# Lead-in of a hyperbolic attention stage: operands of the first two sequences on VectorE, key stacks cleared by ScalarE

### What does this kernel compute?

```python
importance = sigmoid(x @ Wimp.T + bimp); spikes = importance > spike_threshold
alpha = sigmoid(x @ Walpha.T + balpha)
q, k, v = split(x @ Wqkv.T + bqkv)                     # (B, H, T, D)
scores_euclid = einsum('bhtd,bhsd->bhts', q, k) / sqrt(D)
qn, kn = safe * q / norm(q), safe * k / norm(k)        # safe = 1.5 * sigmoid(qk_scale)
q_hyp, k_hyp = expmap0(qn), expmap0(kn)                # sinh(n) * u / n, and sqrt(1 + |space|^2)
mdot = maximum(q_hyp0 * k_hyp0 - q_hyp1 @ k_hyp1, 1 + 1e-6)
scores_hyper = -arccosh(mdot)**2 / curv_k
scores = (1 - alpha) * scores_euclid + alpha * scores_hyper
y = (softmax(where(causal, scores, -inf)) * spike_mask) @ v
x = x + y @ Wout.T + bout
```

### What does the change do?

- GpSimd no longer clears the key stacks. ScalarE does, by a copy of the identity scaled by 0.0: the first two at the very start and after the first transpose is copied, the third and fourth after `inverse_roots(0, 0)` and after the last "s" job. The queue of SyncE waits for the stack that a bounce fills, not for all; TensorE no longer waits for any clearing.
- The operands of sequences 0 and 1 (pieces 1 to 5 and 1 to 4) are made on VectorE, later ones on GpSimd as before. The function is the same, with the engine as an argument.
- The order of the first jobs is x, f, f of sequence 0, s(0), then x, f, f of sequence 1, then s(1). Pieces 2 to 5 of sequence 0 come after the projections of sequence 1. GpSimd's splits stand ahead of and behind `x_normalise(2, 0)`.
- The first group of row statistics covers three sequences, not two. The reciprocal root of the others (a power on GpSimd) moves from ahead of the first unit to unit 3 of the first sequence.

```diff
-        early, late = [("x", 0), ("f", 0), ("f", 1)], [("s", 0), ("s", 1)]
+        early = [("x", 0), ("f", 0), ("f", 1)]
+        first_jobs = [(*at, 0) for at in early] + [("s", 0, 0)] + [(*at, 1) for at in early] + [("s", 1, 0)]
...
+        EARLY, LATER = slice(0, 3 * TT), slice(3 * TT, NT + 2 * PAD)
...
             def _(sp):
-                sp.wait_ge(zeroed, 5)
                 def bounce(j, kind):
+                    if j < 2:
+                        sp.wait_ge(stack_zeroed, 2 * j + kind + 1)
...
             def _(pool):
-                moments_pool(pool, g, st, tiles=FIRST)
+                moments_pool(pool, g, st, tiles=EARLY)
...
                 x_normalise(1, 1)
                 for i in range(2):
-                    for k in range(2):
-                        nc.gpsimd.memset(kst[i][k][:, :, :, :], 0.0).then_inc(zeroed, 1)
...
                 pool.wait_ge(setup, 17)
-                for piece in range(1, 6):
-                    front_operands(0, 0, piece)
-                for k in range(2):
-                    split_parts(0, 0, k)
-                for piece in range(1, 5):
-                    front_operands(1, 1, piece)
-                moments_pool(pool, g, st, 1, LATER)
-                moments_done(pool, st, 1)
-
+                split_parts(0, 0, 0)
                 x_normalise(2, 0)
+                split_parts(0, 0, 1)
...
                         hold(b, u)
+                        if (b, u) == (0, 3):
+                            moments_pool(pool, g, st, 1, LATER)
+                            moments_done(pool, st, 1)
...
             def _(pe):
-                pe.wait_ge(zeroed, 9)
...
             def _(act):
+                def zero_stack(i, k):
+                    out = kst[i][k][:, :, :, :].rearrange("p e c t -> p (e c t)").rearrange("p (n q) -> p n q", q=P)
+                    nc.scalar.activation(out, g.ident[0:KROWS, :].unsqueeze(1).broadcast_to([KROWS, 4 * T * NPAIR // (2 * P), P]),
+                                         ACT.Copy, scale=0.0).then_inc(stack_zeroed, 1)
+
+                zero_stack(0, 0)
...
                 for n, (kind, k, j) in enumerate(jobs.first):
                     read(kind, k, j, j, n)
-                    if (kind, k) == ("f", 1):
-                        sigmoid_exp(j, j)
-                        inverse_roots(j, 0)
-                        if j == 0:
-                            inverse_roots(j, 1)
+                    if (kind, k, j) == ("x", 0, 0):
+                        zero_stack(0, 1)
+                    if (kind, k, j) == ("f", 1, 0):
+                        sigmoid_exp(0, 0)
+                        inverse_roots(0, 0)
+                        zero_stack(1, 0)
+                    if (kind, k, j) == ("f", 1, 1):
+                        inverse_roots(0, 1)
+                    if (kind, k, j) == ("s", 1, 0):
+                        zero_stack(1, 1)
+                        sigmoid_exp(1, 1)
+                        inverse_roots(1, 0)
...
             def _(dve):
                 for n, (kind, k, j) in enumerate(jobs.first):
                     read(kind, k, j, j, n)
-                    if (kind, k) == ("f", 1):
-                        norms(j, j)
-                        gates(j)
-
-                halves_vector(dve, g, st, g.X, LATER)
+                    if (kind, k, j) == ("f", 1, 0):
+                        norms(0, 0)
+                        gates(0)
+                        front_operands(dve, v_, 0, 0, 1)
+                    if (kind, k, j) == ("f", 1, 1):
+                        for piece in range(2, 6):
+                            front_operands(dve, v_, 0, 0, piece)
+                    if (kind, k, j) == ("s", 1, 0):
+                        norms(1, 1)
+                        gates(1)
+                        for piece in range(1, 5):
+                            front_operands(dve, v_, 1, 1, piece)
+
+                halves_vector(dve, g, st, g.X, LATER, 6)
```

More of the change, by code:

```diff
@@ L1301, in hyperbolic_attention_stage @@
         w_in, setup, zeroed = sem("weights_in"), sem("setup"), sem("zeroed")
+        stack_zeroed = sem("key_stack_zeroed")
         centred, xs_ready, m_ready, m_read = sem("centred"), sem("xs_ready"), sem("job_ready"), sem("job_read")
@@ L1322, in hyperbolic_attention_stage @@
                      (7, 0, "w", 1, -1), (7, 2, "o", 1, -1)],
-                    before_first(early + late, 1) + [(kind, k, 1) for kind, k in early])
+                    first_jobs)
         def after_front(j, kind, k):
@@ L1363, in hyperbolic_attention_stage, with by_dim, per_pair, front_operands @@
         STEPS = STEPS_S + 5
+        EARLY, LATER = slice(0, 3 * TT), slice(3 * TT, NT + 2 * PAD)
+        def by_dim(x):
+            return x.rearrange("p (k d c) -> p k d c", d=8, c=NPAIR)
+        def per_pair(x, k):
+            return x.rearrange("p (k c) -> p k c", c=NPAIR).unsqueeze(2).broadcast_to([P, k, 8, NPAIR])
+        def front_operands(eng, lib, j, par, piece):
+            f = F[par]
+            fl = lambda x: x[:, :, :].rearrange("p t k -> p (t k)")
+            space = squares[1]
+            first = sq[:, :, :].rearrange("p t (k d c) -> p (t k) d c", d=8, c=NPAIR)[:, :, 0]
+            of_first = lambda x: x[:, :, :].rearrange("p t (k c) -> p (t k) c", c=NPAIR)
+            c = Chain(eng, front, j * STEPS + (0, 0, STEPS_A, STEPS_R, STEPS_Z, STEPS_S)[piece])
+            def refine(i):
+                x, y_, a = squares[i][:, :, :], roots[i][:, :, :], work[i][:, :, :]
+                eng.wait_ge(roots_ready, 2 * j + i + 1)
+                c(lib.tensor_tensor(a, y_, y_, ALU.mult))
+                c(lib.tensor_tensor(a, a, x, ALU.mult))
+                c(lib.tensor_scalar(a, a, -0.5, 1.5, ALU.mult, ALU.add))
+                c(lib.tensor_tensor(y_, y_, a, ALU.mult))
+            if piece == 1:
+                eng.wait_ge(norms_ready, 5 * j + 5)
+                sal = SA[:, bass.ds(j * TT, TT), :]
+                c(lib.tensor_scalar(alpha[:, :, 0:H], alpha[:, :, 0:H], 1.0, 1e-25, ALU.min, ALU.max))
+                c(lib.tensor_tensor(sal, alpha[:, :, 0:H],
+                                   curv[:, :].unsqueeze(1).broadcast_to([P, TT, H]), ALU.mult))
+                c(lib.tensor_scalar(odds[:, :, :], sg[:, :, 0:H], 1e25, 0.0, ALU.min, ALU.max))
+                c(lib.tensor_tensor(odds[:, :, :], odds[:, :, :],
+                                   perodds[:, :].unsqueeze(1).broadcast_to([P, TT, H]), ALU.mult))
+                for t in range(TT):
+                    ins = lib.tensor_tensor(by_dim(ops[:, t, 0, :]), by_dim(f[:, t, 0:P]),
+                                     per_pair(odds[:, t, :], 2), ALU.mult)
+                c(ins)
+                c(lib.tensor_scalar(squares[0][:, :, :], n2[:, :, :], -MASKED, 1e-24, ALU.min, ALU.max))
+                done = STEPS_A
+            elif piece == 2:
+                refine(0)
+                c(lib.tensor_tensor(rn[:, :, :], roots[0][:, :, :], signed[:, :, :].rearrange("p s h -> p (s h)").unsqueeze(1)
+                                   .broadcast_to([P, TT, 2 * H]), ALU.mult))
+                c(lib.tensor_tensor(fl(rn2), fl(rn), fl(rn), ALU.mult))
+                done = STEPS_R
+            elif piece == 3:
+                c(lib.tensor_tensor(of_first(space), of_first(n2), first, ALU.subtract))
+                c(lib.tensor_tensor(of_first(z), of_first(space), first, ALU.subtract))
+                c(lib.tensor_tensor(fl(z), fl(z), fl(rn2), ALU.mult))
+                c(lib.tensor_tensor(fl(space), fl(space), fl(rn2), ALU.mult))
+                c(lib.tensor_scalar(fl(z), fl(z), -MASKED, 1e-8, ALU.min, ALU.max))
+                c(lib.tensor_scalar(fl(gz), fl(z), C[NSERIES], C[NSERIES - 1], ALU.mult, ALU.add))
+                c(lib.tensor_tensor(fl(gz), fl(gz), fl(z), ALU.mult))
+                for k in range(NSERIES - 2, NSERIES - 4, -1):
+                    c(lib.tensor_scalar(fl(gz), fl(gz), C[k], 1.0, ALU.add, ALU.mult))
+                    c(lib.tensor_tensor(fl(gz), fl(gz), fl(z), ALU.mult))
+                done = STEPS_Z
+            elif piece == 4:
+                for k in range(NSERIES - 4, 0, -1):
+                    c(lib.tensor_scalar(fl(gz), fl(gz), C[k], 1.0, ALU.add, ALU.mult))
+                    c(lib.tensor_tensor(fl(gz), fl(gz), fl(z), ALU.mult))
+                c(lib.tensor_scalar(fl(gz), fl(gz), C[0], 1.0, ALU.add, ALU.mult))
+                c(lib.tensor_tensor(fl(rn), fl(rn), fl(gz), ALU.mult))
+                c(lib.tensor_tensor(fl(gz), fl(gz), fl(gz), ALU.mult))
+                c(lib.tensor_tensor(fl(space), fl(space), fl(gz), ALU.mult))
+                c(lib.tensor_scalar(fl(space), fl(space), 1.0, 1.0, ALU.add, ALU.mult))
+                for t in range(TT):
+                    ins = lib.tensor_tensor(by_dim(ops[:, t, 1:3, :].rearrange("p s n -> p (s n)")),
+                                           by_dim(f[:, t, 0:2 * P]), per_pair(rn[:, t, :], 4), ALU.mult)
+                c(ins)
+                done = STEPS_S
```

(28 more changed lines are left out.)

### What did one profiled run look like?

How to read it: one execution, slowest core, us unless ns; L and a number is a source line. 1 busy time by engine, 2 the same in 40 slices (tenths; PEclk the granted TensorE clock), 3 DMA queues, 4 the chain that set the end, 5 groups by cost and what they waited for, 6 DMA issues and landing times. The chain is left out here.

```text
span 3463.6 us, 66790 instructions
## 1 busy us (share of the span) xinstructions
PE 2719.6 (79%) x21298; PEld 1690.0 (49%) x21298; DVE 2339.5 (68%) x5667; ACT 1825.5 (53%) x4163; POOL 1796.9 (52%) x2679
## 2 busy tenths in 40 slices
PE   1666666665788798588678879979999999758877
PEld 0344444443344465244334446557777776624446
DVE  4788888885677488466367748866666665646655
ACT  0788888894466311255346631134445544625546
POOL 5677777776443110555544311055555555855547
PEclk9977877776799899699779989989999999869989
DMA  2222222221333000333133300010000000034310
GB/s 58 54 51 51 53 56 52 52 49 26 74 71 66 23 1 4 74 76 75 26 75 71 67 23 1 1 44 1 0 0 0 0 0 1 15 62 79 76 30 25
DMA packets 136043, 135.16 MB, mean 39 GB/s; under 512 B 25232, under 2 KB 114128, under 8 KB 135504
## 3 DMA queue, kind: packets, MB, share of 16 engines
q1 hardware_dynamic: 135760, 131.65, 17.5%
HBM read 90.14 MB, written 39.85 MB: 38 GB/s over the span
## 5 line engine op out<-in xcount | busy, mean ns | idle before, releaser
L754 DVE TENSOR_REDUCE s_negmax<-s_S 128x4 f32<-128x1024 f32 (+1 forms) x512 | 550.5, 1087 | 287.5 <-PE s_S L637 144.4
L688 ACT ACTIVATE s_probsT<-s_S 128x1024 f32<-128x1024 f32 (+1 forms) x512 | 466.3, 917 | 344.1 <-PE s_S L651 341.4
L957 POOL TENSOR_TENSOR s_probs<-s_probs,s_rinv 128x512 f32<-128x512 f32 (+1 forms) x128 | 188.2, 1471 | 250.1 <-DVE s_rinv L1211 247.5
L1100 ACT ACTIVATE s_probs<-s_S,s_negmax 128x256 f32<-128x256 f32 (+1 forms) x512 | 209.1, 433 | 147.4 <-DVE s_negmax L1201 147.4
L526 POOL TENSOR_SCALAR_AFFINE_SELECT s_probsT<-s_probsT 128x512 f32<-128x512 f32 x256 | 162.0, 637 | 235.9 <-ACT s_probsT L688 233.4
L224 POOL TENSOR_TENSOR rstd<-rstd,neghalf 128x8 f32<-128x8 f32 (+3 forms) x36 | 76.5, 2125 | 393.4 <-DVE rstd L206 343.3
L1750 ACT ACTIVATE s_probs<-s_probs,s_shift,s_SA 128x256 f32<-128x256 f32 (+1 forms) x512 | 236.9, 537 | 0.0
L651 PE MATMUL s_S<-s_qst,s_kst 51*128 51x256 bf16 (+1 forms) x2048 | 189.1, 266 | 58.0 <-DVE s_negmax L754 29.1
L2081 PE MATMUL s_Y<-s_w,s_hid 128*128 128x512 f32 x512 | 230.3, 592 | 0.0
L630 PE MATMUL s_S<-s_kst,s_qst 48*128 48x256 bf16 (+1 forms) x2048 | 196.5, 274 | 28.2 <-DMA s_kst<-scratch 21.4
L1201 DVE TENSOR_REDUCE s_negmax<-s_S 128x4 f32<-128x512 f32 (+1 forms) x128 | 122.4, 956 | 132.7 <-PE s_S L1043 129.6
(11 more groups left out here) (333 smaller groups left out, 7493.6 us busy)
## 6 DMA issues: line engine op xcount, KB each, us to landing
scratch<-s_parts SPq DMA_DIRECT2D x192, 192.0 KB, 2.3
s_kst<-scratch SPq DMA_DIRECT2D x1152, 32.0 KB
s_qst<-scratch SPq DMA_DIRECT2D x768, 32.0 KB
s_qst<-scratch SPq DMA_DIRECT2D x192, 64.0 KB
X<-x SPq DMA_DIRECT2D x4, 512.0 KB, 6.3
s_qst<-s_mT SPq DMA_DIRECT2D x128, 12.0 KB
s_w<-moe_w SPq DMA_DIRECT2D x2, 1024.0 KB, 5.5
out<-X SPq DMA_DIRECT2D x4, 512.0 KB, 5.4
```

What stands on the lines that cost most here:

```text
L688: nc.scalar.activation(probsT[:, p % PRING, :, 0:n], scores_view("e", p)[:, :, 0:n], ACT.Exp).then_inc(exp_done, 1)
L754: v_.tensor_reduce(out=negmax[:, j % 2, t, :, 2 * c4:2 * c4 + 2], in_=view, axis=AX, op=ALU.max, negate=True).then_inc(max_ready, 1)
L957: nc.gpsimd.tensor_tensor(pr, pr, rinv[:, r, :].unsqueeze(2).broadcast_to([P, HC, nk]), ALU.mult).then_inc(norm_done, 1)
L1100: ins = nc.scalar.activation(probs[:, r, h, 0:keys(u) * P], v[:, h // 2, h % 2, :], ACT.Exp, bias=negmax[:, r, h:h + 1], accum_out=rowsum[ ...
```

### How fast was the old version?

| | us |
|---|---|
| median of 3 runs | 3465.54 (3464.23 to 3467.48) |
| the profiled execution's own time | 3465.3 |
| its span | 3463.6 |
| busy PE / DVE / ACT / POOL over the span | 2719.6 / 2339.5 / 1825.5 / 1796.9 |
| busy from 20 to 30 us, PE / DVE / ACT / POOL | 0.00 / 9.76 / 0.00 / 10.00 |
| busy from 160 to 200 us, PE / DVE / ACT / POOL | 27.54 / 34.46 / 35.01 / 30.59 |

### What was predicted before the run?

One chain in the hyperbolic stage's lead-in, the first sequence's key stack, was taken as the bound, not engine load. First scores 18 us sooner less 1 us gave 17 us gain: 3448.5 us, range 3441 to 3458.

### Did it help?

Change in run time: -0.43%.

The changed kernel takes 3448.93 us, the median of 5 runs (3444.98 to 3458.02), against 3466.84 us before (5 runs). The ratio is 0.9957, with a 95% interval of 0.9945 to 0.9968: 17.9 us less. The profiled execution took 3458.02 us and is the slowest of the five, so it shows only 7.3 us less span than the one of before (3463.6). Where the other 10 us went is read further down.

What follows compares the result with a forecast made beforehand.

Steps and rivals of the forecast that it cites:

- 18 us at the first scores: End of the hyperbolic stage's lead-in: first scores near 66 us instead of 83.86, 18 us sooner.
- all sequences queue behind the first one's key stack: Lead-in of the hyperbolic stage: all sixteen sequences wait on one chain, which binds the kernel, not any engine's load.
- VectorE's next job: After the second sequence's operands and 30 tiles of statistics: near 76 us, against 94.91 before, 19 us sooner.
- VectorE steps of 3 to 3.4 us during the clearing: Set-up before the change: small VectorE operations take this long while GpSimd clears, so the set-up ends near 32 us.
- the set-up: VectorE's small operations at the start of the lead-in: end near 21 us instead of near 32.
- ScalarE's clearing: Clearing of a key stack ahead of ScalarE's next copy: about 4 us, from 1.10 us for 1024 columns.
- The walk to the first scores: New order stepped forward: projections and norms 27, first operands 29, second sequence's projections 40.5, last transposes 50, first scores 66 us.
- From that copy to the first scores: Split, store and reload shrink from 24 us to about 15, as the second bounce no longer queues behind the first.
- The moved power: GpSimd's power (5.45 us), moved to unit 3, delays the split the second sequence's stacks wait for by 1 or 2 us.
- VectorE's steps: Operands in the lead-in: some 32 small steps at about 0.23 us in place of GpSimd's 0.3 to 0.4.
- every later sequence runs as before: After the lead-in and the moved power, every sequence keeps its former course.

### Why was the prediction right?

The forecast was 3448.5 us (3441 to 3458), 17 us less than before; measured were 3448.93 us in the first five runs and 3448.64 us in four later ones, against 3466.84 and 3466.11 us, ratio 0.9957 both times. The forecast added it up as 18 us at the first scores, less 1 us for a step of GpSimd, the power that gives the reciprocal roots of the later row statistics, which moves into the third unit of the first sequence.

**The main cause** is that GpSimd no longer clears the four key stacks. With that alone moved to ScalarE in the kernel before, the first scores (the first product of queries and keys) came at 66.69 us instead of 83.86, and the kernel took 3451.18 us against 3466.11, 14.9 of the 17.5 us that the whole change brings, by the medians. The forecast held that all sequences queue behind the first one's key stack. That was right up to the first scores. Behind them VectorE's next job sets when the second sequence starts: with the first operands put back on GpSimd the first scores came 1.3 us later but that job 2.2 us sooner, and the stage's last logarithm was 2.1 us sooner. The forecast did step VectorE's line to that job, but took its sum from the first scores.

**The clearing blocked two engines, and both had to be freed.** TensorE waited for it by a semaphore; VectorE's small set-up steps waited too, without one. The forecast read this from VectorE steps of 3 to 3.4 us during the clearing, and foresaw that the set-up (VectorE's small constants) ends near 21 us; VectorE read the first projection at 20.93. With GpSimd clearing but TensorE not waiting for it, TensorE started at 16.03 us and then stood 14.47 us for VectorE, whose 16-column steps took 6.86, 3.44 and 3.16 us; the first scores came at 74.69 instead of 66.17 us and the kernel took 3456.51 us. One clearing lasts about 3.5 us (13.91 us for four), and each of the three steps ends just behind the end of a clearing: the first, begun 0.13 us into the first clearing, behind the second one, the others behind the one that runs when they begin. Steps of one column (0.15 us) and the reciprocal of 16 columns (0.25 us) ran unhindered beside them. The Trainium skill (SBUF — State Buffer, "SBUF: two separate sides") has GpSimd and certain VectorE operations take a shared pair of ports as an exclusive lock, held for a whole instruction. The steps of 3.44 and 3.16 us agree with that; the one of 6.86 us sat through two instructions of GpSimd.

The kernel in which GpSimd still clears and TensorE does not wait was 9.6 us faster than the one before, and the one with only the clearing moved to ScalarE 14.9. The two do not add up to the 17.5 us of the whole change: what the new order saves behind the first projection (5.9 us there) it pays back in part where ScalarE's clearings stand in its line.

**The walk to the first scores was right in its end**, 66 us forecast and 66.28 measured, with 20.9 for the set-up (21 forecast), 28.6 for the first operands (29), 39.9 for the second sequence's projections (40.5) and 50.2 for the copy of the last transposes (50) on the way. From that copy to the first scores it took 16.1 us, where 15 was forecast. ScalarE's clearing takes 3.60 us, where 4 was estimated (1.10 us for 1024 columns gives 4.4). But the forecast did not ask what the old order would give. With the clearing alone moved, the old order reaches 66.69 us. There the last copy comes at 44.16 us and the first scores 22.5 us behind it, not 16.1. So what the new order saves, as the second store and reload no longer queue behind the first, it pays ahead of the copy: in a ScalarE clearing (29.12 to 32.7 us) and in operands that wait for the second sequence's projections.

**VectorE's next job** was forecast at 76 us and came at 74.61, 20.3 sooner than before where 19 was said. **The moved power** was forecast to give back 1 to 2 us. GpSimd's step behind it had 18.8 us of the 20.3 us lead, and the store of the second sequence's inner parts 19.1: 1.2 to 1.5 us, as forecast. At that sequence's first logarithm the lead was 18.2 us in the first profile and 19.1 in a second one; these 0.9 us lie between store and scores, not in the power. Whether the new place pays all the same is less clear. With the power ahead of the first unit (the clearing alone moved) TensorE stood 8.69 us after its first scores, and VectorE's job came 4.4 us later than in the changed kernel, although the first scores were only 0.5 us later. How much of this 4.4 us is the power's was not tried by itself; the order of jobs differs too.

**What the forecast did not see** is that the part of the change that moves the first operands from GpSimd to VectorE costs time. It priced VectorE's steps rightly (0.23 us against 0.32 on GpSimd for a product of 64 columns) but not what they cost in VectorE's line. With the operands of the first two sequences on GpSimd and all else as changed, the first scores came at 67.46 us, 1.3 later, but VectorE's job at 72.32 instead of 74.57 and the stage's last logarithm at 781.98 instead of 784.12; the kernel took 3444.87 us against 3448.64, with runs that overlap. So some 2 us were given away, and the good total of the forecast holds an error that was too small to show in it. The Trainium skill (GPSIMD Engine Reference, "Engine selection") sends elementwise work to VectorE, as GpSimd is about half as fast with two inputs. A product takes 1.4 times as long there for 64 columns and 1.8 times for 256 (0.70 us against 0.38), and still it was the better place, since VectorE had 30 tiles of statistics ahead of its next job.

**That every later sequence runs as before** held in the trace until the stage's last units (18.2 us sooner at the second sequence's first logarithm, 17.3 at the last one). The rest of a single execution goes with TensorE's granted clock: the first profile lost 3 us in the tail of the stage, where a window stood at 0.50 (1.2 GHz) and its like before at 1.00 (2.4 GHz), and 8.4 us in the fourth stage, where the clock rose to 1.00 later. In a second profile of the same kernel the fourth stage took 317.6 us instead of 322.8, and the changed stage ended 19.4 us sooner than before instead of 14.3. The 8.4 us are variation between executions, not a cost of the change. That the clock is their whole cause was not tried.

### What carries over to other kernels?

Look at what an idle-looking helper does at the start of a stage: here a clearing held an engine that never waits for it, and the sign was small steps of that engine that ended with the helper's instruction. Removing the wait brought only part of the gain; the work had to go to an engine that did not collide, into a place where it was idle. And when a chain is moved to a faster engine, price the line of that engine too: a step that is faster by a third is no gain if the engine already comes last at the next meeting point.

### What was not expected of the hardware?

- One VectorE step of 16 columns took 6.86 us, through two of GpSimd's clearings one after the other, although it began 0.13 us into the first. So its wait was not limited to one instruction of GpSimd.
- ScalarE clears as fast as GpSimd: 3.60 us for 96x4096 bf16 by a copy with scale 0.0, against 3.53 for a memset (13.97 us for four before). No VectorE step beside ScalarE's clearing at 17.10 us took more than 0.85 us, and that one stood beside a clearing of a value tile on GpSimd (0.95 us from 17.32).
- GpSimd's power takes 1.03 us for 4 columns, 1.34 for 6, and 5.45 for 30 as for 32.
